# All K rows moved straight from the split parts, in a fused cross-attention and expert FFN kernel

**Profile.** One profiled execution on the slowest core, in us unless ns is written; L12 is line 12 of the kernel. 1 busy time (PEld: TensorE's weight loads), 2 busy tenths in 40 slices (PEclk: granted clock), 3 DMA queues, 4 the chain that ended last, 5 costly groups with the idle time before them and its releaser, 6 DMA issues.

```text
span 756.8 us, 14867 instructions
## 1 busy us (share of the span) xinstructions
PE 739.0 (98%) x6074; PEld 397.1 (52%) x6074; DVE 591.2 (78%) x789; ACT 538.0 (71%) x1000; POOL 83.6 (11%) x111
## 2 busy tenths in 40 slices
PE   5999999999999999999999999999999998999998
PEld 4754444444444444444444444444444444779988
DVE  2758889999999999999999999999997136754341
ACT  3612278888898888988888888888889865383450
POOL 5421214100000021000002100000210000062000
PEclk9999999999999999999999999999999999999999
DMA  9888780000101010010101001010100000030011
GB/s 234 212 164 227 192 299 10 23 23 8 31 2 32 22 40 23 8 31 2 32 23 39 25 6 31 2 32 2 39 6 4 10 1 9 14 105 1 29 36 49
DMA packets 23907, 39.30 MB, mean 52 GB/s; under 512 B 4731, under 2 KB 13764, under 8 KB 23840
## 3 DMA queue, kind: packets, MB, share of 16 engines
q1 hardware_dynamic: 21022, 33.97, 17.0%
q0 software_dynamic: 1792, 4.18, 1.9%
q10 hardware_dynamic: 1026, 0.21, 0.2%
HBM read 22.27 MB, written 13.50 MB: 47 GB/s over the span
## 4 chain that ended last, share of the span: by engine, by line
PE 93%; DVE 3%; DMA 2%; ACT 1%; issue 0%; SPq 0%; DVEq 0%; ACTq 0%
PE ps L1231 29%; PE ps L1211 22%; PE ps L1193 17%; PE ps L1303 3%; PE ps L1168 2%; PE ps L1268 2%; PE ps L1422 2%; PE ps L1420 2%; PE ps L1421 2%; PE ps L1400 2%; PE ps L1401 2%; PE ps L1405 2%; PE ps L1151 2%; PE ps L1157 1%; PE ps L1127 1%; DVE part_max L953 1%
## 5 line engine op out<-in xcount | busy, mean ns | idle before, releaser
L953 DVE TENSOR_REDUCE part_max<-ps 128x2 f32<-128x804 f32 x512 | 482.9, 990 | 38.2 <-PE ps L1193 30.5
L806 ACT ACTIVATE r_p<-ps 128x512 f32<-128x512 f32 (+1 forms) x832 | 441.7, 596 | 83.7 <-PE ps L1211 66.5
L1231 PE MATMUL ps<-r_p,v_all 128*32 128x256 f32 (+2 forms) x3200 | 252.8, 399 | 0.7 <-ACT r_c L786 0.3
L1211 PE MATMUL ps<-r_kq 50*128 50x512 f32 (+1 forms) x832 | 229.0, 458 | 1.7 <-ACT r_p L806 1.6
L1193 PE MATMUL ps<-r_kq 48*128 48x402 f32 x1024 | 217.9, 397 | 0.8 <-DVE part_max L953 0.8
L1211 PEld LDWEIGHTS ps<-r_kq 50*128 50x128 f32 (+1 forms) x832 | 107.4, 180 | 118.9 <-ACT r_p L806 91.2
L1193 PEld LDWEIGHTS ps<-r_kq 48*128 48x128 f32 x1024 | 99.5, 184 | 81.8 <-issue 44.7
L1231 PEld LDWEIGHTS ps<-r_p,v_all 128*32 128x32 f32 (+1 forms) x3200 | 68.0, 108 | 102.1 <-issue 66.0
L1095 DVE TENSOR_TENSOR hid<-r_c,hid 128x512 fp32r<-128x512 f32 x32 | 24.7, 780 | 35.9 <-ACT hid L852 35.7
L865 ACT ACTIVATE r_c<-ps,b_sb 128x512 f32<-128x512 f32 x32 | 21.9, 687 | 27.2 <-PE ps L1405 24.6
L1422 PE MATMUL ps<-w_high,hid 128*128 128x256 f32 x128 | 36.0, 281 | 0.0
(11 more groups left out here) (117 smaller groups left out, 467.2 us busy)
## 6 DMA issues: line engine op xcount, KB each, us to landing
r_kq<-q_terms SPq DMA_DIRECT2D x32, 192.0 KB, 3.6
r_kq<-k_terms SPq DMA_DIRECT2D x8, 600.4 KB
q_terms<-q_part SPq DMA_DIRECT2D x8, 512.0 KB, 4.5
k_terms<-k_part SPq DMA_DIRECT2D x4, 800.5 KB, 11.0
xs<-in_x SPq DMA_DIRECT2D x4, 512.0 KB, 12.0
q_terms<-q_part SPq DMA_DIRECT2D x8, 256.0 KB, 4.6
xs<-in_x POOLq DMA_DIRECT2D x1, 2048.0 KB, 12.2
out_x<-xs SPq DMA_DIRECT2D x16, 128.0 KB, 1.7
```

The lines of the kernel that those rows point to most:

```text
L806: act.activation(probs[0:rows, s % PR, j, :], ps[0:rows, e % NE, :], ACT.Exp, scale=SCALE).then_inc(prob_s, 1)
L953: dve.reduce_max(part_max[:, unit % 2, :, j, t, quarter], ps[:, bank:bank + 2, 0:MW], AX.X).then_inc(max_s, 1)
L1211: pe.matmul(ps[0:rows, e % NE, :], kpack[half, pair, kt * P:kt * P + rows], qbuf[half, pair, :], start=True, stop=True).then_inc(score_s, 1)
L1231: last = pe.matmul(ps[j * COL:(j + 1) * COL, V_BANK, cols], v, probs[0:rows, s % PR, j, cols], start=(kt == 0), stop=(kt == KT - 1 and par ...
```

**Timings so far.**

| what | value |
|---|---|
| time, median of 3 runs | 755.71 us (755.56 to 760.7) |
| profiled execution: its own time, its span | 758.89 us, 756.8 us |
| PE / DVE / ACT / POOL busy, share of the span | 98% / 78% / 71% / 11% |
| chain that ended last | PE 93%, DVE 3%, DMA 2%, ACT 1% |
| granted TensorE clock | 0.998 |
| store of K terms, 800.5 KB and 400.2 KB: issue to landing | 11.0 us, 9.9 us |
| DMA traffic over the span | 39.30 MB |

**Computes.**

```python
h = layernorm(x)
q, k, v = h @ wq + bq, ctx @ wk + bk, ctx @ wv + bv          # split into 16 heads of 16
x = x + softmax(q @ k.T / 4) @ v @ wo + bo
h = layernorm(x)
e = argmax(h.mean(axis=tokens) @ Wr + br)                    # one expert for the whole batch row
x = x + relu(h @ W1[e] + b1[e]) @ W2[e] + b2[e]
```

**Patch.** K and the first group's Q rows are moved from the parts in SBUF to `kpack` and `qbuf` by transfers of 16 rows, one for each head and term; the round trip of K through memory is gone (Q of later groups and chunks still takes it). The first pair's second half is issued by POOL, the rest by SP. The loads of x for chunks 1 to 3 are issued by POOL behind its six transfers, their statistics are made by DVE after items 8, 10 and 12 of the first maxima, and the normalisation of these chunks goes from DVE to ACT. Eleven of the 13 V products and the turning of x chunk 1 move from ahead of the first maxima to between them; the fillers ahead of them go from 24 to 6, and the fillers between them are run only once all steps are made. GpSimd splits K's second half (items 5 to 8) in place of Q's first split. The unused `sel` tile is dropped.

```diff
-    POOL_SPLITS = [0, 2]
-    STATS_AT = (13, 14, 20)
-    LN_AT = 8
+    POOL_SPLITS = [0, 5, 6, 7, 8]
+    STATS_ITEMS = (8, 10, 12)
+    LN_ITEM = 14
+    V_EARLY = 2
-    KEEP_FIRST = (24, 2)
+    KEEP_FIRST = (6, 2)
...
-        PRE += [("k", n, 1) for n in range(len(KN))] + [("v", n, 0) for n in range(KT)]
+        PRE += [("k", n, 1) for n in range(len(KN))] + [("v", n, 0) for n in range(V_EARLY)]
+        GAP = len(PRE)
+        PRE += [("v", n, 0) for n in range(V_EARLY, KT)] + [("q", 0, 1)]
         PRE += [("x_t", 1, b) for b in range(CB)]
-        GAP = len(PRE)
-        PRE += [("q", 0, 1)]
...
+        def move_k(eng, g, j, a, p, landed):
+            b, r = divmod(g * HG + 2 * j + a, HB)
+            for t in [t for t in range(NT) if TERMS_K[t] == p]:
+                eng.dma_start(kpack[HALF * a + t:HALF * a + KR:NT, g * GP + j, :].bitcast(fp32),
+                              k_part[r * D:(r + 1) * D, "hl".index(p), b, :].bitcast(fp32)).then_inc(landed, 16)
+        def first_rows(eng, j, halves, landed):
+            eng.wait_ge(high_s, STAGED.index(("q", 0, 0)) + 1)
+            for a in halves:
+                move_q(eng, j, a, "h", landed)
+            wait_split(eng, STAGED.index(("q", 0, 0)))
+            for a in halves:
+                move_q(eng, j, a, "l", landed)
+            eng.wait_ge(fills_s, 3)
+            for p in "hl":
+                wait_k(eng, 0, p)
+                for a in halves:
+                    move_k(eng, 0, j, a, p, landed)
...
         @block.sync                      # SP
-            for n in range(1, NC):
-                load_x(n)
...
+            first_rows(sp, 0, [0], first_s[0])
+            for j in range(1, GP):
+                first_rows(sp, j, [0, 1], first_s[j])
+            store_q(0, 0)
+            for g in range(1, NG):
+                for p in "hl":
+                    wait_k(sp, g * HG // HB, p)
+                    for j in range(GP):
+                        for a in range(2):
+                            move_k(sp, g, j, a, p, left_s[g])
...
         @block.gpsimd                    # POOL, ahead of its split of K item 5
+                if i == BY_POOL[1]:
+                    first_rows(pool, 0, [1], first_p)
+                    for c in range(1, NC):
+                        pool.dma_start(xs[:, c * TQ:(c + 1) * TQ, :], ...).then_inc(x_s[c], 16)
...
         @block.scalar                    # ACT, in its loop over PRE
+                if i > GAP and kind == "x_t" and b == 0:
+                    if n == 1:
+                        act.wait_ge(off_s0, 1)
+                    for t in range(n * TQ, (n + 1) * TQ):
+                        act.activation(xs[:, t, :], xs[:, t, :], ACT.Identity, bias=off_x[:, t - TQ:t - TQ + 1],
+                                       scale=rstd[:, t:t + 1]).then_inc(xn_a, 1)
...
         @block.vector                    # DVE, in its loop over the items
             for n in range(NITEMS):
                 take_max(n)
+                if n in STATS_ITEMS:
+                    c = STATS_ITEMS.index(n) + 1
+                    dve.wait_ge(x_s[c], 16)
+                    layer_stats(range(c * TQ, (c + 1) * TQ))
+                if n == LN_ITEM:
+                    dve.wait_ge(sqrt_s, 2)
+                    dve.reciprocal(rstd[:, TQ:TT], sd[:, TQ:TT]).then_inc(rstd_s, 1)
+                    dve.wait_ge(rstd_s, 2)
+                    dve.scalar_tensor_tensor(off_x[:, :], mv[:, TQ:TT, 0], -1.0, rstd[:, TQ:TT],
+                                             ALU.mult, ALU.mult).then_inc(off_s0, 1)
...
         @block.tensor                    # PE, between the first maxima
-                keep_first(KEEP_FIRST[1] if made == upto else 0)
+                keep_first(KEEP_FIRST[1] if made == len(steps) else 0)
```

More of the change, by code:

```diff
@@ L192, in cross_attention_then_expert_ffn @@
         x_high = over("xn_t", 0, "x_high", [P, CB, TOK], f32r)
-        sel = sb("sel", [H, CB, P])
         wo_sb = sb("wo_sb", [P, CB, C])
@@ L210, in cross_attention_then_expert_ffn @@
         eps_sb = sb("eps_sb", [P, 1])
+        off_x = sb("off_x", [P, TT - TQ])
         den_flat = sb("den_flat", [P, H * QC // P])
@@ L224, in cross_attention_then_expert_ffn @@
         top_at = sb("top_at", [1, 8], u32)
-        k_dram = nc.dram_tensor("k_terms", (C, NT, KEYS), fp32, kind="Internal").ap()
         den_dram = nc.dram_tensor("denominators", (NC - 1, H, QC), fp32, kind="Internal").ap()
@@ L247, in cross_attention_then_expert_ffn @@
         ident_s = sem("ident_ready")
-        sel_s = sem("selection_half_ready")
         fills_s = sem("fills_ready")
         v_s = sem("v_biased")
+        first_s = [sem(f"first_group_pair_moved{j}") for j in range(GP)]
+        first_p = sem("first_pair_moved_by_pool")
+        off_s0 = sem("offsets_ready")
+        xn_a = sem("xn_ready_act")
         krows_s = sem("rows_of_ones_ready")
@@ L262, in cross_attention_then_expert_ffn @@
         parts_p = sem("parts_ready_pool")
-        kstored_s = [sem(f"k_stored{g}") for g in range(NG)]
         qout_s = [sem(f"q_parts_stored{n}") for n in range(NC)]
@@ L448, in span, with move_q, wait_k @@
             return (KO[n], KN[n]) if kind == "k" else (n % QR * QC, QC)
+        K_MOVES = 2 * GP * NT
+        def move_q(eng, j, a, p, landed):
+            rows = slice((2 * j + a) * D, (2 * j + a + 1) * D)
+            for t in [t for t in range(NT) if TERMS_Q[t] == p]:
+                eng.dma_start(qbuf[HALF * a + t:HALF * a + KR:NT, j, :].bitcast(fp32),
+                              q_part[rows, "hl".index(p), 0, 0:QC].bitcast(fp32)).then_inc(landed, 16)
+        def move_k(eng, g, j, a, p, landed):
[3 more added lines that the diff above has]
+                              k_part[r * D:(r + 1) * D, "hl".index(p), b, :].bitcast(fp32)).then_inc(landed, 16)
+        def wait_k(eng, b, p):
+            eng.wait_ge(high_s, STAGED.index(("k", len(KN) - 1, b)) + 1)
+            for n in range(len(KN) if p == "l" else 0):
+                wait_split(eng, STAGED.index(("k", n, b)))
+        def first_rows(eng, j, halves, landed):
[10 more added lines that the diff above has]
+                    move_k(eng, 0, j, a, p, landed)
         @block.sync
@@ L539, in move_att @@
                                  att_raw[j * COL:j * COL + D, g, :]).then_inc(left_s[g], 16)
[L541 to L558, removed]
-                    sp.wait_ge(qout_s[0], 32)
[L560 to L565, removed]
+            first_rows(sp, 0, [0], first_s[0])
[8 more added lines that the diff above has]
+                            move_k(sp, g, j, a, p, left_s[g])
+                if g == 1:
+                    sp.wait_ge(qout_s[0], 32)
+                    load_q(g, 0)
+            for j in range(GP):
+                sp.wait_ge(first_s[j], (2 if j else 1) * 2 * NT * 16)
+            sp.wait_ge(first_p, 2 * NT * 16)
+            sp.sem_inc(left_s[0], K_MOVES * 16)
+            sp.sem_inc(q_s[0], 32)
             store_q(0, 1)
@@ L578, in _ @@
             for g in range(NG):
-                sp.wait_ge(left_s[g], 32)
+                sp.wait_ge(left_s[g], K_MOVES * 16)
             def chunk(c, last):
@@ L634, in _ @@
                                    pattern=[[-1, P]], channel_multiplier=1).then_inc(ident_s, 1)
[L635 to L644, removed]
             pool.memset(eps_sb[:, :], EPS).then_inc(fills_s, 1)
@@ L659, in _ @@
                 kind, n, b = STAGED[i]
+                if i == BY_POOL[1]:
+                    first_rows(pool, 0, [1], first_p)
+                    for c in range(1, NC):
+                        pool.dma_start(xs[:, c * TQ:(c + 1) * TQ, :],
+                                       x_in[0].rearrange("(t p) c -> p t c", p=P)[:, c * TQ:(c + 1) * TQ, :]
+                                       ).then_inc(x_s[c], 16)
                 o, w = span(kind, n)
@@ L682, in _ @@
             pool.wait_ge(pre_s, len(PRE))
+            pool.wait_ge(rows_s[0], 64)
             pool.dma_start(xs[:, :, :], x_in[0].rearrange("(t p) c -> p t c", p=P)).then_inc(xr_s, 16)
@@ L694, in _ @@
                 for g in range(NG):
-                    pool.wait_ge(left_s[g], 32 + (n + 1) * (HG + 1) * 16)
+                    pool.wait_ge(left_s[g], (K_MOVES + (n + 1) * (HG + 1)) * 16)
                 pool.dma_start(den_flat[:, :], den_dram[n].rearrange("h (w q) -> (h w) q", q=H * QC // P)
@@ L739, in _ @@
                     act.wait_ge(small_s, 80)
-                if i == NEED + LN_AT - 1:
+                if i == pre_at("q", 0, 1):
                     act.wait_ge(stats_s, TT)
                     act.activation(sd[:, TQ:TT], mv[:, TQ:TT, 1], ACT.Sqrt, bias=eps_sb[:, 0:1]).then_inc(sqrt_s, 1)
+                if i > GAP and kind == "x_t" and b == 0:
[4 more added lines that the diff above has]
+                                       scale=rstd[:, t:t + 1]).then_inc(xn_a, 1)
                 if not by_act(PRE[i]):
@@ L770, in _ @@
                         act.wait_ge(qout_s[n - QR], CB * 32)
```

(27 more changed lines are left out.)

**After the run.** The kernel now needs 1.1% more time.

| kernel | median us (lowest to highest) | ratio to the kernel before, 95% interval |
|---|---|---|
| before | 756.85 (755.56 to 760.7) | 1 |
| changed | 766.06 (765.0 to 768.37) | 1.0111 [1.0085, 1.0137] |

The change makes the kernel about 1.1% slower, some 8 to 9 us. The forecast of 748.5 us (742 to 757) missed it, and had the wrong direction. The profiled execution of the changed kernel spans 764.2 us, against 756.8 us.

A forecast was written before the change was run, and what follows sets the result against it. PE was taken to bound the kernel: 14.5 us gained before the first maximum, 8 us given back inside the stretch, which ends near 96 us, 7 us earlier. Forecast 748.5 us, range 742 to 757 us.

The forecast's parts named there:

- PE has only about one item of slack: At three turns of x, PE waits while ACT normalises four tiles (some 1.7 us): 1 us or less each, 2 us in all.
- PE is the bound: Whole kernel: from the first maxima on PE is nearly always busy, so what ends earlier there ends the kernel earlier.
- its losses in the stretch (2, 5 and 2 us): First maxima: V products and turns about 2 us, statistics about 5 us, waits for ACT 2 us; summed there as 8 us.
- Fillers: held to be free: Between first maxima: two fillers beside steps not made are gone, but DVE sets the pace; no gain counted.
- The start: Ahead of the first maxima: two V products and six fillers remain, so the first comes at about 32 us, 14.5 us gained.
- Transport: Before the first maximum: the first pair needs about 0.8 MB without a trip through memory, so data should be there by then.
- The strongest way to a slower kernel: Late 16-row transfers, x loads queued behind: first maximum at 42 us or later, 764 us; slower by over 1% had chance 0.12.
- Statistics: Between first maxima: DVE takes over three rounds of 1.8 us that it can't hide behind, about 5 us.
- V products: Between first maxima: eleven V products and two turns make an item 1.25 us instead of 1.04 us, about 2 us more.

**Why the prediction was wrong.**

**The main cause.** The kernel became slower because ACT's normalisation of x stands between a Q part and the turn of x that PE needs next. PE stops three times for 3.1 us, and after each stop it runs for a time at half its clock. With fillers in the stops, the clock stayed at 1.00 and the time fell from 766.1 to 757.5 us (ratio to the kernel before 1.0111 to 0.9987). With the four normalising instructions put ahead of the Q part, the stops were gone, the clock was whole in that stretch, and the kernel took 749.0 us (ratio 0.9878). In the stretch from the first maximum to the first score that is 69.0, 60.4 and 52.0 us: 8.6 us by the clock, 8.4 us by the stops.

**The step that failed** was "PE has only about one item of slack: 1 us or less at each of three places, 2 us in all". ACT's work was underrated twice: four tiles took 2.06 us, not 1.7 us, and the 1.32 us that ACT spends on the Q part ahead of them was not put in the same queue. From the end of PE's Q product to the turn of x that is about 3.5 us, and PE had one maximum product of 0.4 us to fill it. The stops were 9.3 us, not 2 us. The second term that failed was left out altogether: the forecast had PE at full clock all through, and the low clock cost 8.6 us. The row that showed PE busy 56.50 of 56.50 us in this stretch at a clock of 1.00 was read as "PE is the bound"; it was so full because fillers made it so. In the kernel before without the fillers between items, PE was busy 8.2 of the 10 us from 60 us on. Nobody asked what the clock would do with 18 of 24 fillers ahead and nearly all of those between gone and new waits in their place. The forecast's sum also has slips: its losses in the stretch (2, 5 and 2 us) make 9 us and not 8, and a first maximum at 32 us and a stretch of 65 us end at 97 us and not 96.

The Trainium skill says in "TensorE: Matmul & The Clock Gate", section "HAM oscillation — how this bites in real kernels", that a wait for a transfer which leaves PE idle can put its clock back to the lower rate, so that the work behind each wait starts slow. The changed kernel's trace agrees, here with waits for ACT: three stops of 3.1 us, three stretches at 0.52, 0.55 and 0.65.

**Fillers: held to be free, cost about 5 us.** The forecast held that the fillers beside items cost nothing because DVE sets the pace there. Taking them out of the kernel before made its stretch 6.0 us shorter (44.8 for 50.8 us); putting them back into the kernel with the normalisation ahead made it 5.0 us longer. In the kernel before without them, the time behind the stretch grew by 4.7 us, with the clock at 0.50 from 91 to 103 us, and the whole stayed as it was (758.5 us, ratio 0.9989). So there they cost some 5 to 6 us and went with a steady clock.

**The start: 10.8 us gained, 14.5 us foretold.** The first maximum came at 35.7, not 32 us. The K products were through 2.8 us later, at 31.45 us. Two copies of rows of ones, issued by POOL 1.7 us earlier because the fill of the unused tile `sel` was gone, held back the load of the third context group: with the normalisation ahead and the copies issued 3.3 us later, the turn of that group moved from 16.9 to 14.0 us and the first maximum from 35.8 to 32.0 us. A part of this was the clock, 0.57 from 16.5 to 20.5 us after 2.9 us of idle PE: in the kernel without statistics, where the copies were early but that fall did not come, the first maximum was at 33.4 us. The remaining 0.8 us was a wait for a V result before the fillers.

**Transport: right.** The rows were there when the first maximum wanted them. The strongest way to a slower kernel that the forecast named, late transfers, did not happen, and another did; that its 764 us lies near the measured 766.1 us is luck.

**Statistics: 3.1 us, foretold 5 us.** Without them the stretch took 48.9 instead of 52.0 us, so some 2 us of their 5.4 us were hidden.

**V products: 1.44 us per item, foretold 1.25 us.** Between maxima a V product took 1.06 us (37.70 minus 36.26 us is an item of 1.44 us), where 13 in a row took 0.87 us each. It is at most 2 us over 11 items, as three of them fell among the rounds of statistics, where DVE sets the pace.

With the stops gone the kernel's time is what was foretold, 749.0 for 748.5 us, and that is luck: by these stretches the missing fillers' 5 us and the statistics' 2 us made up for what the start (3.7 us) and the V products fell short by, and the 2 us counted for stops did not arise.

**What to carry to other kernels.**

When work moves from one engine to another, write down the whole queue of the engine that gets it, in order, from the event that PE produces to the event that PE waits for; an idle share of that engine says nothing about it. A PE that is 100% busy because of filler products has slack in its work, but its clock may rest on them: before a change thins it out, price both the fillers' own cost and the half clock that can follow a stop. And a tile fill that seems useless may be what delays a transfer past one that matters more, so look at what each removed instruction held back.

**What the runs showed of the hardware.**

Falls of the clock followed stops of PE of 2.9 to 3.1 us in the changed kernel (they ended at 16.8, 62.8, 75 and 90.6 us). The length of a stop alone does not decide it: a stop of 2.67 us, which ended at 16.6 us in the kernel with fillers in its three later stops, was followed by 0.58, and one of 2.98 us, which ended at 10.5 us in the kernel without statistics, by 1.00. Nor is the time at the low clock fixed: worked out from the mean clocks of the stretches, an estimate, it was 8.4, 9.9 and 3.4 us behind the last three stops of the changed kernel, while PE counted as busy nearly throughout. And the clock also fell with no stop over about 1 us, in the kernel before without its fillers (0.50 from 91 to 103 us) and in the kernel with the copies later (0.66 from 46 to 56 us). What decides these falls is open.

Two small copies of 87.6 KB slowed larger transfers. Windows of the changed kernel, which issues them at 5.2 us, then of the kernel that issues them from 8.5 us on; the last two numbers are DMA share and GB/s:

```profile
12.00:13.00 1.00, 1.00 (x3) 0.36 (x2) 0.96 (x3) 0.00 (x0) 0.00 (x0) 1.00 1.10 144
```

```profile
12.00:13.00 1.00, 1.00 (x3) 0.66 (x2) 0.96 (x4) 0.00 (x0) 0.00 (x0) 1.00 0.98 286
```

The DMA engines show as fully busy in both, at half the rate in the first. The Trainium skill says in "DMA: Bandwidth & Descriptors", section "Why a DMA increments its semaphore by 16 and not by 1", that a transfer is spread over the largest number of engines, up to 16, that divides the outermost dimension of both its sides, with an exception for some copies that GpSimd issues; these copies are issued by GpSimd and have an outermost dimension of 2, so by that rule without the exception each would lie on two engines. No run here shows on which engines they lay, and whether that or something else about them held the load back is open.
